# Convolution taps ordered by row, evictions first in VectorE's step, and the channel mix one chunk further ahead

**Profiler page.** How to read it: one execution, slowest core, us unless ns; L and a number is a source line. 1 busy time by engine, 2 the same in 40 slices (tenths; PEclk the granted TensorE clock), 3 DMA queues, 4 the chain that set the end, 5 groups by cost and what they waited for, 6 DMA issues and landing times.

```text
span 4751.4 us, 149686 instructions
## 1 busy us (share of the span) xinstructions
PE 3589.9 (76%) x60162; PEld 2566.6 (54%) x60162; DVE 3185.6 (67%) x4936; ACT 2156.5 (45%) x2845; POOL 30.5 (1%) x36
## 2 busy tenths in 40 slices
PE   2887878688786887868778786887868778687874
PEld 1564555555565565555655555564555655555561
DVE  6767767586675766758577675766757677575662
ACT  1334445444454444545444453544535444454544
POOL 0000000000000000000000000000000000000000
PEclk9998989899898998989889898988989889898985
DMA  8768687786877778687786877868687786876656
GB/s 210 183 154 202 168 209 189 185 209 166 212 181 190 204 181 207 172 205 199 192 205 165 214 188 186 210 169 209 177 201 199 191 204 162 206 195 149 153 141 171
DMA packets 414675, 892.63 MB, mean 188 GB/s; under 512 B 85316, under 2 KB 209348, under 8 KB 410308
## 3 DMA queue, kind: packets, MB, share of 16 engines
q10 hardware_dynamic: 214272, 458.97, 38.3%
q1 hardware_dynamic: 199620, 423.09, 35.9%
HBM read 569.77 MB, written 311.95 MB: 186 GB/s over the span
## 4 chain that ended last, share of the span: by engine, by line
issue 90%; PE 3%; DMA 3%; DVE 1%; ACTq 1%; ACT 1%; SPq 1%; POOL 0%; POOLq 0%; DVEq 0%
PE ps L542 2%; DMA x<-s_x_split 1%; ACTq L400 1%; DMA gt<-in_x 1%; PE ps L630 1%; PE ps L632 0%; DVE gt L796 0%; DVE x L807 0%; SPq L237 0%; DMA zt<-s_x_split 0%; DMA s_dw_out<-dwt 0%; PE ps L561 0%; ACT xs L429 0%; DMA x<-s_dw_out 0%; ACTq L391 0%
## 5 line engine op out<-in xcount | busy, mean ns | idle before, releaser
L542 PE MATMUL ps<-zh,wt 64*64 64x448 f16 (+1 forms) x34560 | 1828.2, 365 | 588.9 <-DVE x L807 533.8
L542 PEld LDWEIGHTS ps<-zh,wt 64*64 64x64 f16 x34560 | 1262.4, 115 | 1290.6 <-issue 998.0
L358 ACT ACTIVATE zh<-xt,v 128x896 f16<-128x896 f32 x448 | 509.1, 1136 | 1740.7 <-PE ps L542 1389.3
L542 PE MATMUL ps<-zl,wt 64*64 64x448 f16 (+1 forms) x17280 | 873.8, 336 | 0.0
L796 DVE SCALAR_TENSOR_TENSOR gt<-gt,v,x 128x896 f32<-128x896 f32 x434 | 496.6, 1145 | 497.5 <-DMA x<-s_x_split 435.9
L770 DVE TENSOR_TENSOR zl<-z,zh 128x896 f16<-128x896 f32 x448 | 486.3, 1086 | 458.5 <-ACT z L361 456.0
L542 PEld LDWEIGHTS ps<-zl,wt 64*64 64x64 f16 x17280 | 610.4, 106 | 176.2
L561 PE MATMUL ps<-x,w1n 64*64 64x448 f32 x3584 | 476.8, 596 | 294.1 <-DMA x<-s_dw_out 149.4
L807 DVE SCALAR_TENSOR_TENSOR x<-ps,v,xt 64x448 f32<-64x448 f32 x896 | 612.4, 683 | 13.4
L429 ACT ACTIVATE gt<-ps,v 64x448 f32<-64x448 f32 x868 | 546.3, 629 | 11.1
L815 DVE BATCH_NORM_STATS2 st<-x 128x6 f32<-128x448 f32 x896 | 516.5, 618 | 15.5
(11 more groups left out here) (95 smaller groups left out, 1426.9 us busy)
## 6 DMA issues: line engine op xcount, KB each, us to landing
xs<-in_x SPq DMA_DIRECT2D x478, 224.0 KB, 4.4
xt<-in_x SPq DMA_DIRECT2D x454, 224.0 KB, 3.5
xt<-in_x ACTq DMA_DIRECT2D x442, 224.0 KB, 3.7
out_y<-gt ACTq DMA_DIRECT2D x434, 224.0 KB, 3.5
out_y<-gt SPq DMA_DIRECT2D x434, 224.0 KB, 3.3
s_x_split<-x ACTq DMA_DIRECT2D x896, 56.0 KB, 3.4
zt<-s_x_split SPq DMA_DIRECT2D x256, 196.0 KB, 6.2
s_dw_out<-dwt ACTq DMA_DIRECT2D x256, 196.0 KB, 3.4
```

The source lines that it names most:

```text
L358: nc.scalar.activation(zh[:, ring(c), 1:W + 1], xt[:, c % XS], ACT.Identity, bias=col(NB1), scale=col(R1)).then_inc(zh_done, 1)
L542: ins = nc.tensor.matmul(ps[tile_of(h, g), conv_bank(c) + g, e * W:(e + rows) * W], wt[halves[h], hl, 3 * ky + kx, :], zz[halves[h], row:r ...
```

**Starting point.**

| what | value |
|---|---|
| median of three runs | 4754.11 us (4751.78 to 4754.72) |
| the profiled execution | 4753.3 us; span 4751.4 us |
| busy share: TensorE, VectorE, ScalarE | 76%, 67%, 45% |
| mean granted TensorE clock | 0.887 |
| DMA | 892.63 MB, mean 188 GB/s |
| TensorE convolution matmuls (`zh` terms) | 1828.2 us busy, 588.9 us idle before them, of it 533.8 us until the eviction of line 807 |
| VectorE remainder `zl`, one | 1086 ns |
| VectorE statistics of `x1` or of a loaded chunk, one of two per chunk | 618 or 615 ns |
| ScalarE `zh` and `z32`, one each | 1136 and 1119 ns |
| ScalarE GELU of a chunk, three instructions | 622 + 2 x 629 ns |

**Computes.**

```python
def _L0_conv_ref(x, weight, bias, channel_mask, input_channel_mask):
    w_eff = weight * channel_mask[:, None, None, None] * input_channel_mask[None, :, None, None]
    y = jax.lax.conv_general_dilated(x, w_eff, window_strides=(1, 1), padding=((1, 1), (1, 1)), ...)
    return y + (bias * channel_mask)[None, :, None, None]

def _L1_conv_ref(x, w_1xk, b_1xk, w_kx1, b_kx1, w1, b1):       # SPLIT = 16, K = 31
    x1, x2 = (x[:, :SPLIT], x[:, SPLIT:])
    x1 = _dwconv(x1, w_1xk, b_1xk, [(0, 0), (PAD, PAD)])
    x1 = _dwconv(x1, w_kx1, b_kx1, [(PAD, PAD), (0, 0)])
    out = jnp.concatenate((x1, x2), axis=1)
    out = jnp.einsum('bchw,oc->bohw', out, w1[:, :, 0, 0]) + b1[None, :, None, None]
    return jax.nn.gelu(out, approximate=False)

x = x + _L0_conv_ref(_gn(x), ...)     # _gn: group norm over 32 groups
x = x + _L1_conv_ref(_gn(x), ...)
```

**Patch.**

- A convolution chunk runs its taps by input row instead of by term: all three terms of one row of taps, then the next. The order of rows is top, middle, bottom, except in every fourth chunk, which begins with the middle row. It starts once its own input chunk is there, and waits for the chunk below only before the last row of taps.
- A new semaphore `conv_top` counts the end of the top row's taps, and the overwriting of a ring slot (by ScalarE and VectorE) waits for it and no longer for the end of the whole chunk.
- VectorE's step of the phase was remainder, statistics, residual sum, eviction, statistics of `x1`. It becomes eviction, statistics of `x1`, remainder, the next chunk's residual sum, statistics.
- ScalarE does the GELU of chunk j + 1 at the end of step j, behind the step's normalisation, saves and loads; its store of chunk j is issued just ahead of that.
- TensorE's mix runs three chunks ahead of the step instead of two (three mixes ahead of step 0), and stands behind the convolution chunk in each step. It still uses one pair of PSUM banks, so each mix waits for the GELU of the one before.
- The loads for the statistics are issued one chunk later.

```diff
--- before.py
+++ after.py
...
@@ -284,8 +284,8 @@
                 m = n + 1
                 ahead = SB if mix else SA0
                 for j in range(CH):
-                    if mix and j:
-                        store(sp, n, j - 1, 1)
+                    if mix:
+                        store(sp, n, j, 1)
                     if conv:
                         if j + 6 < CH:
                             load_x(sp, m, j + 6, (0,))
@@ -295,14 +295,12 @@
                             load_x(sp, m + 1, j + 6 - CH, (0,))
                             if j == CH - 1:
                                 load_edge(m + 1, 0)
-                    if stats and j + ahead + 2 < CH:
-                        load_stats(sp, m + 1, j + ahead + 2, (0,))
+                    if stats and j + ahead + 1 < CH:
+                        load_stats(sp, m + 1, j + ahead + 1, (0,))
                     if not mix and j == 1:
                         skew_out()
                     if not mix and j == 3:
                         toe_back()
-                if mix:
-                    store(sp, n, CH - 1, 1)
             def between(n, conv, stats):
                 if stats:
...
@@ -352,7 +350,7 @@
             def norm(m, c):
                 big = m * CH + c
                 act.wait_ge(x_in[c % XS], 32 * (XU * m + c // XS + 1))
-                act.wait_ge(conv_done, big + 1)
+                act.wait_ge(conv_top, big + 1)
                 if c == 0:
                     act.wait_ge(g1_step, G1_STEPS * (m + 1))
                 nc.scalar.activation(zh[:, ring(c), 1:W + 1], xt[:, c % XS], ACT.Identity,
@@ -403,6 +401,23 @@
             def phase(n, mix, conv, stats):
                 m = n + 1
+                def gelu(j):
+                    restore(n, j)
+                    if stats and j < 2:
+                        act.wait_ge(stat_used, (m + 1) * CH + SB + 3)
+                    if last(n) and j >= 2:
+                        act.wait_ge(o_out[j % 4], 1 + 32 * (OU * n + j // 4))
+                    else:
+                        act.wait_ge(o_out[(j + 2) % 4], 1 + 32 * (OU * n + (j - 2) // 4 + 1))
+                    g, b = result(n, j), mix_bank(n, j)
+                    nc.scalar.activation(flat(g[:, 0:2]), ps[:, b, 0:N], ACT.Gelu, bias=col(BU), scale=1.0)
+                    for h in range(2):
+                        ins = nc.scalar.activation(flat(g[halves[h], 2:4]), ps[halves[1 - h], b + 1, 0:N],
+                                                   ACT.Gelu, bias=v[halves[h], BU:BU + 1], scale=1.0)
+                    ins.then_inc(gelu_done, 1)
+                if mix:
+                    gelu(0)
                 for j in range(CH):
                     if conv:
                         if j + 3 < CH:
@@ -413,24 +428,6 @@
                                 norm_edge(m + 1, 1)
                         if j == 4:
                             norm_edge(m, 0)
-                    if mix:
-                        if j % DG == 0 and j // DG + 2 < CH // DG:
-                            load_d(j // DG + 2)
-                        restore(n, j)
-                        if stats and j < 2:
-                            act.wait_ge(stat_used, (m + 1) * CH + SB + 3)
-                        if last(n) and j >= 2:
-                            act.wait_ge(o_out[j % 4], 1 + 32 * (OU * n + j // 4))
-                        else:
-                            act.wait_ge(o_out[(j + 2) % 4], 1 + 32 * (OU * n + (j - 2) // 4 + 1))
-                        g, b = result(n, j), mix_bank(n, j)
-                        nc.scalar.activation(flat(g[:, 0:2]), ps[:, b, 0:N], ACT.Gelu, bias=col(BU), scale=1.0)
-                        for h in range(2):
-                            ins = nc.scalar.activation(flat(g[halves[h], 2:4]), ps[halves[1 - h], b + 1, 0:N],
-                                                       ACT.Gelu, bias=v[halves[h], BU:BU + 1], scale=1.0)
-                        ins.then_inc(gelu_done, 1)
-                        if j:
-                            store(act, n, j - 1, 0)
                     if conv and j:
                         save(m, j - 1)
                     if conv and j + 6 < CH:
@@ -438,10 +435,14 @@
                     elif conv and stats:
                         load_x(act, m + 1, j + 6 - CH, (1,))
                     ahead = SB if mix else SA0
-                    if stats and j + ahead + 2 < CH:
-                        load_stats(act, m + 1, j + ahead + 2, (1,))
-                if mix:
-                    store(act, n, CH - 1, 0)
+                    if stats and j + ahead + 1 < CH:
+                        load_stats(act, m + 1, j + ahead + 1, (1,))
+                    if mix:
+                        if j % DG == 0 and j // DG + 2 < CH // DG:
+                            load_d(j // DG + 2)
+                        store(act, n, j, 0)
+                        if j + 1 < CH:
+                            gelu(j + 1)
                 if conv:
                     save(m, CH - 1)
...
@@ -522,27 +524,38 @@
                 return got
             def conv_chunk(m, c):
                 big = m * CH + c
-                upto = big + (1 if c == CH - 1 else 2)
                 at = turn(convs, NI * CH + EV0)
-                pe.wait_ge(zh_done, upto)
+                pe.wait_ge(zh_done, big + 1)
+                pe.wait_ge(zl_done, big + 1 + ZL0)
                 if c in (0, CH - 1):
                     pe.wait_ge(edge_zl[c == 0], m + 1)
-                pe.wait_ge(zl_done, upto + ZL0)
                 wait_turn(evac_done, at, convs)
-                terms = [(hl, zz, ee, ky, kx) for hl, zz, ee in ((0, zh, eh), (1, zh, eh), (0, zl, el))
-                         for ky in (1, 0, 2) for kx in range(3)]
+                terms = ((0, zh, eh), (1, zh, eh), (0, zl, el))
+                rows = (1, 0, 2) if c % 4 == 0 else (0, 1, 2)
                 late = []
-                for k, (hl, zz, ee, ky, kx) in enumerate(terms):
-                    for h, g in TILES:
-                        for edge, row, rows, e in pieces(c, h, g, ky):
-                            if edge:
-                                late.append((hl, ee, ky, kx, h, g, e))
-                                continue
-                            ins = nc.tensor.matmul(
-                                ps[tile_of(h, g), conv_bank(c) + g, e * W:(e + rows) * W],
-                                wt[halves[h], hl, 3 * ky + kx, :], zz[halves[h], row:row + rows, kx:kx + W],
-                                start=(k == 0), stop=(k == len(terms) - 1), skip_group_check=True)
+                for q, ky in enumerate(rows):
+                    if q == 2 and c < CH - 1:
+                        at = turn(tails, NI * CH + ZL0 + 2)
+                        pe.wait_ge(zh_done, big + 2)
+                        wait_turn(zl_done, at, tails, 2 if c == CH - 2 else 1)
+                    for t, (hl, zz, ee) in enumerate(terms):
+                        for kx in range(3):
+                            for h, g in TILES:
+                                for edge, row, nr, e in pieces(c, h, g, ky):
+                                    if edge:
+                                        late.append((hl, ee, ky, kx, h, g, e))
+                                        continue
+                                    ins = nc.tensor.matmul(
+                                        ps[tile_of(h, g), conv_bank(c) + g, e * W:(e + nr) * W],
+                                        wt[halves[h], hl, 3 * ky + kx, :], zz[halves[h], row:row + nr, kx:kx + W],
+                                        start=(q == 0 and t == 0 and kx == 0), stop=(q == 2 and t == 2 and kx == 2),
+                                        skip_group_check=True)
+                    if ky == 0:
+                        ins.then_inc(conv_top, 1)
                 for hl, ee, ky, kx, h, g, e in late:
                     ins = nc.tensor.matmul(ps[tile_of(h, g), conv_bank(c) + g, e * W:(e + 1) * W],
                                            wt[halves[h], hl, 3 * ky + kx, :], ee[halves[h], kx:kx + W],
@@ -594,12 +607,13 @@
                 if not mix:
                     conv_chunk(m, 1)
                 if mix:
-                    mix_chunk(n, 0)
+                    for j in range(3):
+                        mix_chunk(n, j)
                 for j in range(CH):
-                    if mix and j + 1 < CH:
-                        mix_chunk(n, j + 1)
                     if conv and j + 2 < CH:
                         conv_chunk(m, j + 2)
+                    if mix and j + 3 < CH:
+                        mix_chunk(n, j + 3)
                     if stats and j == CH - 8:
                         group(g1_step, G1_STEPS * (m + 1) + 1, g1_mm, 0, mv[:, 0, 0:1])
                     if stats and j == CH - 7:
...
@@ -764,7 +778,7 @@
             def rest(m, c):
                 big = m * CH + c
-                dve.wait_ge(conv_done, big + 1)
+                dve.wait_ge(conv_top, big + 1)
```

(26 more changed lines are left out.)

**Estimate beforehand.** VectorE was to set the pace, with the restore loop making phases 194 us against 222 us. Minus about 4 us each for third mix and transfers, 15 x 20 = 300 us plus some 10 us saved gave 4440 us (4290 to 4640).

**After the run.** Run time went up by 7.9%.

The changed kernel took 5123.65 us (5112.39 to 5138.15, four runs) against 4752.94 us before, a ratio of 1.079 (95% interval 1.075 to 1.083): slower by 371 us. It lies outside the predicted range.

What follows compares the result with a forecast made beforehand.

Steps and rivals of the forecast that it cites:

- both of TensorE's waits nearly go: Convolution-and-mix phases: eviction directly behind the convolution and earlier-freed ring slots nearly remove TensorE's waits, 4.21 us for eviction in one step.
- A step of 7.94 us, read as one chain in every step: Phases before the change: convolution, normalisation, remainder, statistics, residual sum, then eviction; 7.94 us against TensorE's undisturbed 6.1 us.
- The new loop: Changed phases: statistics, ScalarE's issues and the restore, landing before the next residual sum; 7.2 us per first-half step.
- The same loop as the way to end slower: Restore exposed in every step, TensorE's mix held by GELU; 8.2 us steps, 4860 us in all; slower overall had chance 0.07.
- The second half, 6.6 us: Second half of each phase: 6.6 us put on a step for the new loop, 13 such steps.
- The price of a third mix ahead, 4 us for each phase: Ahead of each phase: the third mix waits for a GELU, costing about 4 us.
- Some 10 us gained in the first phase, which has no mix: First phase, without a mix: some 10 us saved, besides 300 us from the fifteen phases.
- Transfers near their limit, 212 GB/s in a phase: Changed phases: transfers at 212 GB/s come near the busiest stretch, 236 GB/s, costing about 4 us per phase.

Runs made afterwards that it cites:

- the early restore: The kernel after, with ScalarE issuing the restore of chunk j + 1 right behind its normalisation in step j; 4899.11 us, ratio 1.032 to the kernel before.

**Why the prediction was wrong.**

The kernel after is slower, 5124 us against 4753 us, because the change put the transfer that restores 16 channels of `x1` behind the store in ScalarE's queue, and so behind the residual sum of the chunk before. That made a loop through two engines and a transfer: residual sum and statistics 2.2 us, wait and issues up to the restore 1.5 us, the restore's own issues 1.1 us, landing 3.7 us, 8.5 us in a step, where VectorE has 6.6 us of work. With that one call moved ahead of the statistics load, the load of filtered planes and the store, and everything else left as changed, the kernel took 4312 us instead of 5124 us, below the 4753 us before. This is shown; the rest in order, each step of the prediction first:

- **With the eviction first and the ring slots freed early, both of TensorE's waits nearly go.** Right. Its idle time before the convolution matmuls fell from 589 to 74 us. Freeing the slots early was worth nothing by itself: with the tap order and the finer waits alone the kernel took 4758.5 us, 0.3% above the kernel before. What the early eviction is worth alone no run shows.
- **A step of 7.94 us, read as one chain in every step.** Wrong reading. The mean hid two kinds of step, 12.1 us next to a load of filtered planes and 6.6 us else, which was already VectorE's pace. In the long ones the restore landed late behind 448 KB of planes in the same queue, and the eviction behind the residual sum was held. With the tap order alone four steps in a row took 32.5 us; with that load in addition moved behind the GELU they took 30.0 us, and the kernel 4604 us instead of 4758. Normalisation and remainder, which the finer waits relieve, were not what ended last there.
- **The new loop (statistics, ScalarE's issues, restore, next residual sum): 7.2 us for a step of the first half.** This is the step that failed. The prediction named the loop and gave no terms for the 7.2 us; its steps measured 9.0 us, and 11.9 us next to a plane load, 9.7 us on average. The kernel before had 0.8 us for the restore's two issues and 2.7 us from there to the landing (medians in the phases), and by an estimate with these the loop is 2.2 + 1.5 + 0.8 + 2.7 = 7.2 us. In the kernel after the two were 1.3 and 3.4 us, now that the restore stood straight behind a store of 224 KB; that the store is the reason is argued from its place, not tried alone. And the plane loads stayed ahead of the restore, so the long steps stayed too.
- **The same loop as the way to end slower: 8.2 us a step, 4860 us, part of a chance of 0.07.** The mechanism came as described, with TensorE's mix held by the GELU behind it (1086 us before the mix, 294 before the change). Only its size and its chance were too small.
- **The second half, 6.6 us.** Measured 7.1 us. Without statistics loads the loop is shorter by VectorE's statistics and one issue, but there the restore's two issues took 1.9 us, and the loop was still above TensorE's 6.1 us.
- **The price of a third mix ahead, 4 us for each phase.** The part of an image outside of the phase's normalisations grew by 9.2 us, and by 8.1 us in the fast variant with the restore moved, so the restore's place explains little of it; with the tap order and the finer waits alone it is 3.3 us. How the remainder divides was not tried.
- **Some 10 us gained in the first phase, which has no mix.** About right: 15.8 us.
- **The last phase, where the mix runs alone.** The prediction put nothing for it. There the residual sum, the store, the restore's issues and the next GELU became one chain of 5.8 us a step instead of 3.5 us, and the end of the kernel grew by 56 us; with the restore moved it took 183.2 us, 1 us more than before.
- **Transfers near their limit, 212 GB/s in a phase.** No sign of it: the fast variant moved 224 GB/s within its phases, the slow kernel 175.
- **The restore can also be too early.** Issued straight behind the normalisation it waits for its mix, and the save, two loads and the store queue behind it ahead of the next GELU: 8.8 us a step, 4899 us. Of the three places tried only the one between the two is off both loops.
- **Clock.** The longer waits were paid twice. In the slow kernel 24 matmuls that take 1.35 us at a granted clock of 1.00, the 2.4 GHz level, took 2.54 us at 0.50, the 1.2 GHz level, behind a wait of 2.1 us for the GELU and the mix. Over the whole kernel TensorE's busy time rose from 3590 to 3676 us with as many matmuls. The mean granted clock was 0.887 before, 0.872 after and 0.913 with the restore moved.

**What to carry to other kernels.**

When work is reordered, write down for each engine queue what every issue now stands behind, the waits of its neighbours included, and add up each loop through all queues, in every kind of phase, with the landing time of a transfer that follows a large one; the busy shares (ScalarE 43%, VectorE 62%) tell nothing of such a loop. In this kernel the short transfer that an engine was about to need did best of the three places tried where it stood behind the issues that were free to go (save, x load) and ahead of those that wait for VectorE (statistics load, store). Look at single steps before taking a mean: here one step in four took 12.1 us, and the others, at 6.6 us on average, already ran faster than the 7.2 us that was predicted for the changed kernel.

**What the runs showed of the hardware.**

- ScalarE issues transfers while activations that stand ahead of them still wait: the save at 2557.01 goes out during the GELU of 2556.74 to 2558.67, and ahead of the normalisation at 2558.69, which the program puts before it. The Trainium skill, "TensorE: Matmul & The Clock Gate", section "Architectural detail: the array is 16× 32×32, not 1× 128×128", gives ScalarE a strictly in-order queue of 8 entries; the trace agrees in kind, its depth no run here shows. A block of issues behind a semaphore has nothing to hide under: 4.5 us of ScalarE idle before the GELU of the early restore.
- One issue of a 224 KB store or load occupied ScalarE's queue for a median of 0.5 us in every kernel. The restore's pair of issues took a median of 1.9 us in the 237 steps of the kernel after in which SyncE's and ScalarE's stores started within 0.3 us of each other, and 1.2 us in the 210 steps in which they were apart. That the two queues hinder each other is a reading, not tried.
- The same 56 KB restore landed in a median of 2.9 us before, 4.2 us in the kernel after (directly behind the store), 5.2 us with the statistics load moved away (also directly behind the store, with SyncE's store at the same moment) and 3.2 us behind the x load. Issued within 4 us behind the two plane loads it landed in 5.8 us before and 7.0 us after, elsewhere in the phases in 2.5 and 4.1 us. The Trainium skill, "DMA: Bandwidth & Descriptors", section "Queues, rings and completion order", says that on each DMA engine a queue's descriptors are consumed in the order of their ring; by that rule a short transfer waits for the large one ahead of it, and the trace agrees where the planes stand ahead. The step from 4.2 to 5.2 us that rule does not give, since ScalarE's own queue had less ahead of the restore there.
